# Block-diagonal keys placed by DMA, and the feed-forward's relu taken twice on ScalarE with the difference on GpSimd

**Profile.** How to read it: one execution, slowest core, us unless ns; L and a number is a source line. 1 busy time by engine, 2 the same in 40 slices (tenths; PEclk the granted TensorE clock), 3 DMA queues, 4 the chain that set the end, 5 groups by cost and what they waited for, 6 DMA issues and landing times.

```text
span 444.9 us, 8168 instructions
## 1 busy us (share of the span) xinstructions
PE 375.0 (84%) x2862; PEld 359.3 (81%) x2862; DVE 338.2 (76%) x684; ACT 172.1 (39%) x347; POOL 206.6 (46%) x193
## 2 busy tenths in 40 slices
PE   2967889899999499968999499976999499948784
PEld 2867789799999499958999499976999499947773
DVE  4785657876799867996689948997689956994474
ACT  2552424444545225441535315441535324430240
POOL 2366811681159603692068612693067710392051
PEclk9985889999999799996999889997999799997895
DMA  8913010301000410041000310022000110000001
GB/s 258 396 38 122 1 31 1 112 12 33 1 0 1 145 31 0 0 141 34 0 0 0 145 31 0 0 83 92 0 0 1 47 33 1 1 24 1 0 2 47
DMA packets 11459, 20.78 MB, mean 47 GB/s; under 512 B 2704, under 2 KB 4272, under 8 KB 11056
## 3 DMA queue, kind: packets, MB, share of 16 engines
q1 hardware_dynamic: 11152, 19.94, 13.3%
q10 hardware_dynamic: 288, 0.59, 0.4%
HBM read 18.43 MB, written 2.10 MB: 46 GB/s over the span
## 4 chain that ended last, share of the span: by engine, by line
PE 64%; DVE 20%; issue 7%; DMA 3%; ACT 2%; SPq 2%; POOL 1%; DVEq 0%; POOLq 0%; ACTq 0%
PE ring L349 27%; PE p_v L402 10%; DVE h_s L727 8%; PE p_s L349 6%; DVE h_s L729 6%; PE p_t L389 4%; PE p_v L405 4%; PE ring L437 3%; PE p_s L371 3%; DMA x_t<-in_x_t 3%; PE p_s L375 2%; PE ring L421 2%; DVE diff L786 1%; ACT w L1050 1%; PE ring L417 1%
## 5 line engine op out<-in xcount | busy, mean ns | idle before, releaser
L349 PE MATMUL ring<-w_s,h_s 128*128 128x256 f32 x384 | 62.4, 332 | 40.3 <-DVE h_s L729 40.3
L349 PEld LDWEIGHTS ring<-w_s,h_s 128*128 128x128 f32 x384 | 59.3, 240 | 42.2 <-DVE h_s L729 39.6
L1019 ACT ACTIVATE prob_t<-p_t 128x640 f32<-128x640 f32 x64 | 45.2, 706 | 80.5 <-PE p_t L390 79.9
L1009 ACT ACTIVATE prob<-diff 128x512 f32<-128x512 f32 x64 | 40.9, 638 | 83.4 <-DVE diff L786 83.2
L1175 POOL TENSOR_TENSOR k_bd<-k_s,side_mask 128x616 fp32r<-128x616 f32 x30 | 37.0, 1256 | 64.4 <-ACT k_s L1025 50.8
L402 PE MATMUL p_v<-v_bd,prob_t 128*128 128x34 f32 x512 | 65.2, 273 | 1.8 <-ACT prob_t L1019 1.8
L402 PEld LDWEIGHTS p_v<-v_bd,prob_t 128*128 128x128 f32 x512 | 63.8, 195 | 3.3 <-ACT prob_t L1019 2.6
L779 DVE TENSOR_REDUCE neg_max<-p_s 128x4 f32<-128x308 f32 x128 | 57.5, 472 | 9.1 <-PE p_s L375 5.1
L1191 POOL TENSOR_TENSOR var_eps<-mean_var,eps 128x2 f32<-128x2 f32 x23 | 4.5, 197 | 117.1 <-DVE mean_var L813 58.6
L786 DVE TENSOR_TENSOR diff<-p_s,neg_max 128x308 f32<-128x308 f32 x128 | 54.6, 467 | 0.1
L349 PE MATMUL ring<-xn_s,w_s 128*128 128x256 f32 x384 | 49.7, 286 | 0.0
(11 more groups left out here) (103 smaller groups left out, 686.2 us busy)
## 6 DMA issues: line engine op xcount, KB each, us to landing
ctx_t<-in_ctx_t SPq DMA_DIRECT2D x16, 256.0 KB, 3.5
x_t<-in_x_t SPq DMA_DIRECT2D x7, 512.0 KB, 4.0
ctx_ab<-in_ctx_ab SPq DMA_DIRECT2D x8, 256.0 KB, 3.9
w<-in_w SPq DMA_DIRECT2D x2, 1024.0 KB, 10.1
x_n<-in_x_n SPq DMA_DIRECT2D x8, 256.0 KB, 2.7
out<-o_n SPq DMA_DIRECT2D x7, 256.0 KB, 2.0
rows<-in_rows SPq DMA_DIRECT2D x1, 1024.0 KB, 10.0
m_i<-in_mask SPq DMA_DIRECT2D x8, 77.0 KB, 2.3
```

What stands on the lines that cost most here:

```text
L349: last = pe.matmul(o, lhs(l), rhs(r), start=start and n == 0, stop=stop and n == 2)
L1019: act.activation(prob_t[:], pt_flat, ACT.Copy).then_inc(prob_t_ready[layer], 1)
```

**Starting point.**

- median of 3 runs: 444.95 us (443.17 to 446.23)
- span of the profiled execution: 444.9 us
- TensorE matmuls busy: 375.0 us (84%)
- VectorE busy: 338.2 us (76%)
- GpSimd busy: 206.6 us (46%)
- ScalarE busy: 172.1 us (39%)
- share of the chain that ended last: PE 64%, DVE 20%, issue 7%, DMA 3%

**Computes.**

```python
# layer 0
v = value.reshape(B, -1, HEADS, HEAD_DIM) @ wv      # keys and queries likewise
scores = jnp.einsum('bqhd,bkhd->bhqk', q, k)
attn = jax.nn.softmax(jnp.where(mask == 0, -1e20, scores) / 16.0)
x = layernorm(merge(attn @ v) @ w_out + b_out + query, g1, beta1)
ff = jax.nn.relu(x @ w_ff1 + b_ff1) @ w_ff2 + b_ff2
x = layernorm(ff + x, g2, beta2)
# layer 1: query x, keys and values from the same context
scores = jnp.where(mask == 1, -1e9, jnp.einsum('bqhd,bkhd->bhqk', q, k) / 4.0)
out = merge(softmax(scores) @ v) @ W_O.T + x
out = layernorm(out, gamma, beta)
```

**Change tried.** The two `k_bd` tiles are set to zero once, by two memsets on GpSimd at the start. After that each head's 16 rows of keys are copied into their block by DMA: 8 transfers for a layer and sequence, issued by SyncE, whose loop is unrolled. ScalarE waits for these transfers before it overwrites `k_s`. ScalarE runs the relu twice on each bank, once into the high part `h_s[:, 0]` and once into `h_t`, and GpSimd subtracts the first from the second for the rest; VectorE's two operations for the split are gone. The second product of the feed-forward waits for the splits by group of two chunks instead of for the last. `k_bd[0]` for sequence 0 is likewise moved by DMA, behind the loads of the weights in SyncE's order.

```diff
-            with eng.Fori(2, B - 1) as i:
-                body(i, i, i - 1, i - 2)
+            if rolled:
+                with eng.Fori(2, B - 1) as i:
+                    body(i, i, i - 1, i - 2)
+            else:
+                for i in range(2, B - 1):
+                    body(i, i, i - 1, i - 2)
...
+            def keys_to_blocks(layer, b):
+
+                sp.wait_ge(k_b_ready[layer], nth(b, 1))
+                for r in range(HH):
+                    rows = slice(r * HD, (r + 1) * HD)
+                    if layer == 0:
+                        h = r % BH
+                        dst = k_bd[0][rows].rearrange("p r c (n h) k -> p (r c n) h k", n=BANKS)[:, :, h, :]
+                        src = k_s[0][rows].rearrange("p r c n k -> p (r c n) k")
+                    else:
+                        dst = k_bd[1][rows].rearrange("p r c h k -> p (r c) h k")[:, :, r, :]
+                        src = k_s[1][rows].rearrange("p r c k -> p (r c) k")
+                    sp.dma_start(dst.bitcast(F32), src.bitcast(F32)).then_inc(k_bd_moved[layer], 16)
...
             sp.dma_start(wo1[:], d["wo1"]).then_inc(ld_qo1w, 16)
             sp.dma_start(wk1[:], d["wk1"]).then_inc(ld_kv1w, 16)
             sp.dma_start(wv1[:], d["wv1"]).then_inc(ld_kv1w, 16)
+            sp.wait_ge(k_bd_zeroed[0], 1)
+            keys_to_blocks(0, 0)
+            sp.wait_ge(k_bd_zeroed[1], 1)
 
             def body(i, b, p, t):
+                if p is not None:
+
+                    if later(p):
+                        sp.wait_ge(scores_mm[1], nth(p - 1, UNITS * BANKS, UNITS * BANKS - 1))
+                    keys_to_blocks(1, p)
...
+                if more(b):
+                    sp.wait_ge(scores_mm[0], nth(b, UNITS * BANKS, UNITS * BANKS - 1))
+                    keys_to_blocks(0, b + 1)
+
+                    sp.wait_ge(y_ready[0], nth(b, 1))
+                    sp.dma_start(x_n[:], of_batch(d["x_n"], b + 1)).then_inc(ld_xn, 16)
                 if t is not None:
                     sp.wait_ge(o_ready, nth(t, 2, 1))
                     sp.dma_start(of_batch(out, t), o_n[:]).then_inc(stored, 16)
-                if more(b):
-
-                    sp.wait_ge(y_ready[0], nth(b, 1))
-                    sp.dma_start(x_n[:], of_batch(d["x_n"], b + 1)).then_inc(ld_xn, 16)
...
-            iterations(sp, body, last_tail)
+            iterations(sp, body, last_tail, rolled=False)
...
-                if qt == 0:
-                    pe.wait_ge(k_bd_ready[layer], nth(b, 2 * EC, 2 * half + 1))
-                    if layer == 0 and not later(b):
-                        pe.wait_ge(k_bd_first, half + 1)
+                if u == 0:
+                    pe.wait_ge(k_bd_moved[layer], 16 * HH * b + 16 * HH)
...
+            def ff2_rows(b, bank, qt):
+
+                for c in range(FC):
+                    if qt == 0 and c % 2 == 0:
+
+                        pe.wait_ge(h_split, nth(b, FC // 2, max(c // 2, 1)))
+                    last = products(bank[:, qt * E:(qt + 1) * E], lambda l: h_s[:, l, c, qt * P:(qt + 1) * P],
+                                    lambda r: w2_s[:, r, c, :], c == 0, c == FC - 1)
+                last.then_inc(ff2_mm, 1)
...
-                        pe.wait_ge(h_split, nth(p, FC, FC - 1))
-                        to_rows(h_s, w2_s, FC, ring[0], 0).then_inc(ff2_mm, 1)
+                        ff2_rows(p, ring[0], 0)
...
                     if p is not None:
-                        to_rows(h_s, w2_s, FC, ring[1], 1).then_inc(ff2_mm, 1)
+                        ff2_rows(p, ring[1], 1)
...
-            def split(dst, src, done, count):
-
-                dve.tensor_copy(dst[0], src).then_inc(done, 1)
-                dve.wait_ge(done, count)
-                dve.tensor_tensor(dst[1], src, dst[0].bitcast(F32), ALU.subtract).then_inc(done, 1)
...
-            def copy_low_keys_0(c):
-
-                wide = (P, BANKS, BH, KEYS)
-                dve.tensor_tensor(k_bd[0][:, 1, c].rearrange("p (n h) k -> p n h k", n=BANKS),
-                                  k_s[0][:, 1, c].bitcast(F32).unsqueeze(2).to_broadcast(wide),
-                                  side_mask[:].unsqueeze(1).unsqueeze(3).to_broadcast(wide), ALU.mult).then_inc(k_bd_first, 1)
...
-            dve.wait_ge(ld_side_mask, 16)
-            dve.wait_ge(k_b_ready[0], 1)
-            for c in range(EC):
-                copy_low_keys_0(c)
...
-            def split_hidden(b, g):
-                dve.wait_ge(h_ready, nth(b, FC, 2 * g + 1))
-                split([flat(h_s[:, n, 2 * g:2 * g + 2]) for n in range(2)], flat(h_t[:, 2 * g:2 * g + 2]),
-                      h_split, nth(b, FC, 2 * g))
...
-                if p is not None:
-                    split_hidden(p, 0)
                 d_(0)
-                if p is not None:
-                    split_hidden(p, 1)
-                    split_hidden(p, 2)
-
-                if p is not None:
-                    split_hidden(p, 3)
                 d_(1)
...
                 act.wait_ge(h_mm, nth(b, FC // 2, g))
                 for f in (2 * g, 2 * g + 1):
-                    act.activation(h_t[:, f, :], bank[:, (f % 2) * S:(f % 2 + 1) * S], ACT.Relu,
-                                   bias=h_shift[:, f:f + 1]).then_inc(h_ready, 1)
+                    z = bank[:, (f % 2) * S:(f % 2 + 1) * S]
+                    act.activation(h_s[:, 0, f, :], z, ACT.Relu, bias=h_shift[:, f:f + 1])
+                    act.activation(h_t[:, f, :], z, ACT.Relu, bias=h_shift[:, f:f + 1]).then_inc(h_ready, 1)
...
                 if more(b):
+                    act.wait_ge(k_bd_moved[0], 16 * HH * b + 16 * HH)
                     high_part(k_s[0], ring[2][:, 0:EC * BANKS * KEYS], k_mm[0], nth(b + 1, 1), k_a_ready[0])
...
                 if b is not None:
+                    if p is not None:
+                        act.wait_ge(k_bd_moved[1], 16 * HH * p + 16 * HH)
                     high_part(k_s[1], ring[1][:, 0:EC * KEYS], k_mm[1], nth(b, 1), k_a_ready[1])
...
-            def block_keys(layer, b):
-
-                wide = (P, BANKS, BH, KEYS)
-                first = layer == 0 and not later(b)
-                for c in range(EC):
-                    for n in range(2 - first):
-                        if c == 0:
-                            pool.wait_ge((k_a_ready, k_b_ready)[n][layer], nth(b, 1))
-                        if layer == 0:
-                            last = pool.tensor_tensor(k_bd[0][:, n, c].rearrange("p (n h) k -> p n h k", n=BANKS),
-                                                      k_s[0][:, n, c].bitcast(F32).unsqueeze(2).to_broadcast(wide),
-                                                      side_mask[:].unsqueeze(1).unsqueeze(3).to_broadcast(wide), ALU.mult)
-                        else:
-                            last = pool.tensor_tensor(k_bd[1][:, n, c],
-                                                      k_s[1][:, n, c].bitcast(F32).unsqueeze(1).to_broadcast((P, HH, KEYS)),
-                                                      head_mask[:].unsqueeze(2).to_broadcast((P, HH, KEYS)), ALU.mult)
-                        last.then_inc(k_bd_ready[layer], 1 + first)
...
+
+            def low_hidden(b, g):
+                pool.wait_ge(h_ready, nth(b, FC, 2 * g + 1))
+                f = slice(2 * g, 2 * g + 2)
+                pool.tensor_tensor(h_s[:, 1, f], h_t[:, f], h_s[:, 0, f].bitcast(F32), ALU.subtract).then_inc(h_split, 1)
...
-            pool.wait_ge(ld_side_mask, 16)
-            block_keys(0, 0)
+            for layer in range(2):
+                pool.memset(k_bd[layer][:].bitcast(F32), 0.0).then_inc(k_bd_zeroed[layer], 1)
...
                 if p is not None:
-
-                    if later(p):
-                        pool.wait_ge(scores_mm[1], nth(p - 1, UNITS * BANKS, UNITS * BANKS - 1))
-                    block_keys(1, p)
+                    for g in range(FC // 2):
+                        low_hidden(p, g)
...
-                if more(b):
-
-                    pool.wait_ge(scores_mm[0], nth(b, UNITS * BANKS, UNITS * BANKS - 1))
-                    block_keys(0, b + 1)
```

More of the change, by code:

```diff
@@ L86, in build @@
         head_mask = sb("head_mask", [P, HH])
-        side_mask = sb("side_mask", [P, BH])
         v_mask = sb("v_mask", [P, 2, 2 * PAIRS, PW])
@@ L165, in build @@
         ld_fold = sem("ld_fold")
-        ld_side_mask = sem("ld_side_mask")
         ld_v_mask = sem("ld_v_mask")
@@ L202, in build @@
         shift_ready = sem("shift_ready")
-        k_bd_first = sem("k_bd_first")
         beta1_ff2_ready = sem("beta1_ff2_ready")
@@ L210, in build @@
         x_b_ready = sem("x_b_ready")
-        k_bd_ready = pair("k_bd_ready")
+        k_bd_zeroed = pair("k_bd_zeroed")
+        k_bd_moved = pair("k_bd_moved")
         ctx_a_ready = sem("ctx_a_ready")
@@ L252, in build, with iterations @@
         block = ctx.enter_context(nc.Block())
-        def iterations(eng, body, last_tail):
+        def iterations(eng, body, last_tail, rolled=True):
```

(6 more changed lines are left out.)

**Forecast.** TensorE was taken to bound most of a pass, with GpSimd setting the time at the second product after the change. 445 - 39 - 6 + 9 = 409 us, plus 4 put back, gave 413 us, range 403 to 427.

**After the run.** New time over old: 0.912, so faster.

The changed kernel takes 406.27 us (median of 4 runs, 406.0 to 406.5) and the kernel before 445.59 us (443.17 to 446.23). The ratio is 0.912, with a 95% interval of 0.9079 to 0.916.

What follows compares the result with a forecast made beforehand.

Steps and rivals of the forecast that it cites:

- TensorE's wait at the second product is what the change acts on: Feed-forward's second product: TensorE stands until VectorE has split the last hidden group, eight times, 40.3 us in all.
- GpSimd sets the new time: Second product after the change: GpSimd, busy until 295.81, subtracts four times to 300.9; product ends near 301.6, not 308.14.
- 6.5 us in each of six full passes, 39 us, and 6 us more at the ends: Second product: ending earlier saves 6.5 us in six full passes, 39 us; first and last waits give some 6 more.
- The keys' transfers cost nothing within a pass: Key transfers within passes: many microseconds remain before layer 1 or the next pass reads them, so no cost.
- The first keys queue behind the weights: Kernel start: first keys queue behind all weight loads, first scores move from 10.93 to about 23, 9 us lost.
- 4 us put back for new waits behind the gap: Behind the removed gap: the chain of waits may find new partners (ScalarE, the exponentials), so 4 us are added back.
- The rival, key transfers late in every pass, 453 us: Every pass: small key transfers come late, 6 us more for each of eight, about 453 us; slower chance 0.04.

**Why the prediction was right in direction and size, and which steps missed.**

The forecast was 413 us in a range of 403 to 427, faster with a chance of 0.93; measured were 406.27 us.

**Main cause.** The kernel before lost its time where VectorE's splits of the relu ran beside GpSimd's block products of the keys. Beside them the two operations of a split of 128x512 took 1.43 and 1.59 us, with GpSimd idle 0.42 and 0.69 us; the second product of the feed-forward waited 6.06 us for the last split. This is shown, not argued: the kernel before with a single wait added, which puts off GpSimd's block products until the last split, took 401.73 us for 446.46, with no work removed or moved to another engine. The splits are as slow beside GpSimd's other sums (1.65 us for a subtraction), but those on which the product waited met the block products. The change ends the collision by taking the split off VectorE. With this half alone (the relu twice on ScalarE, the subtraction on GpSimd, the product's waits by group) and the keys left on GpSimd, the kernel took 395.23 us. Whether its last 6.5 us against 401.73 come from the work taken off VectorE or from the waits by group is not shown. The other half alone, the keys by transfers and the split left on VectorE, took 420.58 us.

**TensorE's wait at the second product is what the change acts on.** Right: the matmuls' eight waits, 40.3 us, became five, 2.9 us. But the prediction put them down to VectorE having to split the last group, and did not ask why the split took 3 us. That step failed as an explanation; in the kernel with only the block products put off, VectorE still splits and the wait is 1.17 us. The row that told it was in the trace: one pass had fast splits and a wait of 0.64 us.

**GpSimd sets the new time: free at the end of the previous output, then four subtractions of 1.28 us.** Right in its times, and only in part as the limit. They took 5.00 us from 275.01 on, right behind the previous output, and the product ended 1.0 us after them at 281.05, 13.3 us after the start of the hidden layer's first matmuls at 267.76. The prediction had 301.6 against 288.00, 13.6 us. But TensorE came to the product no earlier by its own work: its transposes end at 277.60 and the product starts at 277.58. GpSimd held its last groups up by less than half a us (24 matmuls took 3.47 us for 3.07), and by 2.2 us only in the last pass.

**6.5 us in each of six full passes, 39 us, and 6 us more at the ends.** The six passes gave 39.8 us (0.8 + 39.0), near the forecast by two errors that cancel, and that was luck. Only five passes had the long wait of 6.06 us; the sixth had one of 0.64 us and gained just 0.8 us. And in those five the gain was 7.8 us each (251.52 - 212.57, by five). The 6.5 us are too small in part because they were read from the pass in which the slow clock cost least (it gained 6.9 us, 49.48 to 42.56): there the 24 matmuls after the wait took 4.35 us, in the other four 5.15 to 5.5 (5.28, 5.49, 5.49, 5.15), and 3.07 to 3.5 after the change. The first pass and the stretch behind the last gave 5.2 and 6.0 us, 11.2 together for the 6 predicted: this is the term that missed most.

The clock's part shows in the windows (each row: us, busy us of PE, PEld, DVE, ACT and POOL, granted clock, DMA share, GB/s), first the kernel before in a wait and behind it:

```profile
247.00:253.00 6.00, 0.18 (x1) 0.18 (x2) 5.93 (x5) 0.49 (x1) 5.22 (x4) 0.92 0.59 219
253.00:261.00 8.00, 8.00 (x46) 7.88 (x46) 3.85 (x12) 1.34 (x3) 1.28 (x1) 0.63 0.16 43
```

Then the changed kernel around the same place:

```profile
270.00:284.00 14.00, 13.85 (x115) 13.08 (x114) 7.68 (x19) 9.23 (x23) 12.33 (x10) 1.00 0.25 79
```

TensorE stood for 6 us, and then was granted 0.63 on average over 8 us, between its two levels of 1.2 and 2.4 GHz (0.5 and 1.0); during the product itself, 252.82 to 258.30, it was 0.50. In the changed kernel, with no such gap, it is 1.00, that is 2.4 GHz. So a pass with a wait of 6.06 us gained some 7.8 us when wait and slow matmuls went.

**The keys' transfers cost nothing within a pass.** Right: spread by products on GpSimd (with the split moved) or by DMA, a pass is 42.6 us. But they bring nothing either. The kernel with the split moved and the keys left on GpSimd is as fast (395.23 us) as the changed kernel with only the first keys given back to the products (395.83 us).

**The first keys queue behind the weights: scores from 10.93 to about 23, 9 us lost.** Right in the number, with one part left out. The waits name the transfer, and the timeline has the scores at 22.57:

```profile
9.56 6.39 SPq L300 DMA_DIRECT2D k_bd<-k_s  x8
...
22.57 0.42 PE L394 MATMUL p_s<-m_bias,ident_b 128*128 128x308 bf16 x1 [14.11 <-DMA k_bd<-k_s]
```

The chain that ended last gives the last of the eight as "15.35 7.09 DMA k_bd<-k_s". It copies 38.5 KB from SBUF to SBUF, which in later passes lands in 2.2 us. So the queue explains only some 5 us (7.1 less 2.2). The prediction had no term for issuing: SyncE needs 6.39 us, from 9.56 to 15.95, for its eight issues, while GpSimd and VectorE had the same keys ready at 10.93 before the change. 10.1 us were lost by the first hidden group, and 10.4 us came back with the first keys made by products. The Trainium skill, "DMA: Bandwidth & Descriptors", section "Queues, rings and completion order", has the descriptors of a queue consumed in ring order on each DMA engine. The trace agrees: these eight, issued behind the weights, landed 7.1 to 10.6 us after their issue.

**4 us put back for new waits behind the gap.** Not needed: no new wait of that size appeared in the passes, and TensorE is busy 13.85 us of 14 around the product.

**The rival, key transfers late in every pass, 453 us.** It did not happen; only the first of them is waited for. Its price was added wrong: eight times 6 us on the sum of 409 us is 457.

**From 413 us to the measured time.** The six passes gave 0.8 us more than forecast and the ends 5.2 us more, the start cost 1.1 us more, and the 4 us put back were not needed. That makes 404.1 us, the span of the profiled execution, whose time is 406.19 us.

**What to carry to other kernels.**

When an instruction of VectorE takes two or three times as long in one pass as in another with the same shape, look at what GpSimd does at that moment before moving the work elsewhere; here one wait that orders the two engines was worth 44.7 us, more than the whole rewrite with its loss at the start (39.3 us), and most of what moving the split alone gave (51.2 us). Compare the passes with each other: the odd, fast one names the cause. And short transfers that the first compute needs cost twice behind megabytes of weights in the same queue, once for landing late (7.1 us for 2.2) and once for their issues (6.39 us for eight); for the first sequence another way of making the data can be worth 10 us.

**What the runs showed of the hardware.**

- VectorE and GpSimd slow each other on operations that read SBUF (all 128x512, the block product 128x616): the cast to `h_s` from `w` took 1.43 us beside a GpSimd product and 0.42 us alone, the subtraction 1.59 and 0.69 us, and GpSimd's block product 1.53 us (median) beside VectorE's splits and 1.22 us alone. VectorE's reduction and sum over scores in PSUM took 0.85 us for two with GpSimd busy or idle. The Trainium skill, "SBUF — State Buffer", section "SBUF: two separate sides", calls the port pair shared by the two engines an exclusive lock that an operation holds until it ends. The trace agrees: in the slow pass the two engines' operations end one after the other, some 1.5 us for each pair.
- SyncE took 0.60 us for each issue of a key transfer (16 partitions, rows of 308 bytes), against 0.33 to 0.38 us for the loads of a middle pass of the kernel before. The loads of a middle pass in the changed kernel, whose SyncE loop is unrolled, took 0.38 to 0.60 us, so the difference is not the shape's alone. The eight of one layer keep SyncE issuing for 5.06 us.
